# Score matmuls over 64 rows and 128 columns, early expert loads and a plain final gather in an attention and mixture-of-experts kernel

## The edit

- Score matmuls take 64 rows (8 tokens) and 128 columns; `NJ` goes from 4 to 8. `qk` grows from 3,584 to 5,632 floats per partition and is filled by eight loads of 64 KB per chunk instead of four of 128 KB. The order of scores, and with it the order of values and outputs, changes; the outputs of a chunk are gathered by two transfers instead of one.
- Token t of partition p is token `32 p + t` instead of `128 t + p`, so x, out and `ybuf` are read and written in long runs. The two results of a token lie side by side in `ybuf`.
- Value loads are issued four at a time, and the exponential for the token weights comes ahead of them.
- The weights of the first four tiles are loaded once the tile experts are known. After the scatters the rows of two tiles come first, then the metadata, then two more.
- The accumulating transfers at the end are replaced by plain loads into SBUF and two additions on VectorE.
- Several buffers share memory with others.

```diff
-NJ, NG, NS = 4, 32, 4
+NJ, NG, NS = 8, 32, 4
-SETS = NC // 2
+SETS = NC
+SET = NT // SETS
...
-        x_v = x.rearrange("(t p) c -> p t c", p=P)
-        out_v = out.rearrange("(t p) c -> p t c", p=P)
+        x_v = x.rearrange("(p t) c -> p t c", p=P)
+        out_v = out.rearrange("(p t) c -> p t c", p=P)
+        ybuf_v = ybuf[0:NY].rearrange("(p t k) c -> p t k c", p=P, k=TOP)
...
-                sp.dma_start(oT[:, m % 2], o_heads[m].rearrange("(q p x) -> p q x", q=8, p=P)).then_inc(oT_in[m % 2], 16)
+                heads = o_heads[m].rearrange("(r g p x) -> g p r x", r=4, g=2, p=P)
+                for pg in range(2):
+                    sp.dma_start(oT[:, m % 2, 4 * pg:4 * pg + 4], heads[pg]).then_inc(oT_in[m % 2], 16)
...
+            sp.wait_ge(eid_ready, 1)
+            sp.wait_ge(slot_ready, 1)
+            for u in range(RING):
+                load_weights(u)
             write_outputs(NC - 2)
             gather_outputs(NC - 2)
...
-            sp.wait_ge(eid_ready, 1)
             sp.wait_ge(routed, 16 * TOP * NT)
-            sp.dma_start(metas[:], slots_v[:, :, DM:ROW]).then_inc(metas_in, 16)
-            for u in range(RING):
-                load_tile(u)
+            load_slots(0)
+            load_slots(1)
+            sp.dma_start(metas, slots_v[:, :, DM:ROW]).then_inc(metas_in, 16)
+            load_slots(2)
+            load_slots(3)
...
+            for u in range(NU - RING, NU):
+                sp.wait_ge(y_out[u % RING], 16 * (blocks_out(u) + blocks(u)[1]))
             for n in range(SETS):
-                sp.wait_ge(y_added[n], 16 * TOP)
-                sp.dma_start(out_v[:, 2 * n * TB:2 * (n + 1) * TB, :], xt[:, 2 * n * TB:2 * (n + 1) * TB, :]).then_inc(stored, 16)
+                sp.dma_start(y_of[:, SET * n:SET * (n + 1)], ybuf_v[:, SET * n:SET * (n + 1)]).then_inc(y_in[n], 16)
+            for n in range(SETS):
+                sp.wait_ge(y_added, n + 1)
+                sp.dma_start(out_v[:, SET * n:SET * (n + 1), :], xt[:, SET * n:SET * (n + 1), :]).then_inc(stored, 16)
...
-            pool.wait_ge(fc_added, NC)
-            for k in range(TOP):
-                for n in range(SETS):
-                    if k > 0:
-                        pool.wait_ge(y_added[n], 16 * k)
-                    tiles_, rows = slice(2 * n * TB, 2 * (n + 1) * TB), slice(k * N + 2 * n * CH, k * N + 2 * (n + 1) * CH)
-                    pool.dma_start(xt[:, tiles_, :], ybuf[rows].rearrange("(t p) c -> p t c", p=P), accum_op=ALU.add).then_inc(y_added[n], 16)
...
             exps(0, 1)
-            load_values(1)
             act.wait_ge(gexp_in, 3)
             nc.scalar.activation(gm[:, 4, :], gm[:, 3, :], ACT.Exp).then_inc(gexp, 1)
+            load_values(1, range(0, 4))
             for k in range(1, NC):
                 later = k + AHEAD
                 exps(k, 0)
+                load_values(k, range(4, REGIONS))
...
                 if k + 1 < NC:
-                    load_values(k + 1)
+                    load_values(k + 1, range(0, 4))
...
+            hidden(0)
             slot_weights()
             dve.wait_ge(dst_ready, 1)
-            hidden(0)
...
+            for n in range(SETS):
+                tiles_ = slice(SET * n, SET * (n + 1))
+                dve.wait_ge(y_in[n], 16)
+                v.tensor_tensor(xt[:, tiles_], xt[:, tiles_], y_of[:, tiles_, 0], ALU.add).then_inc(y_half, 1)
+                dve.wait_ge(y_half, n + 1)
+                v.tensor_tensor(xt[:, tiles_], xt[:, tiles_], y_of[:, tiles_, 1], ALU.add).then_inc(y_added, 1)
...
-                for s in range(NS):
+                for s in (2 * h, 2 * h + 1):
                     for pg in range(2):
                         for c in range(4):
                             g = (pg * 4 + c) * NS + s
-                            for r in (2 * h, 2 * h + 1):
-                                rows = slice(32 * r, 32 * r + 32)
-                                last = mm(p_s[32 * c:32 * c + 32, r, s * 64:(s + 1) * 64],
+                            for a in range(2):
+                                rows, at = slice(64 * a, 64 * a + 64), s % 2 * NJ * H
+                                last = mm(p_s[32 * c:32 * c + 32, 2 * h + a, at:at + NJ * H],
                                           qk[rows, b, 1 - pg:3 - pg, :, g].rearrange("p a h -> p (a h)"),
                                           qk[rows, b, 3:, :, g].rearrange("p j t -> p (j t)"),
-                                          start=pg == 0, stop=pg == 1, tile_position=(32 * r, 32 * c))
+                                          start=pg == 0, stop=pg == 1, tile_position=(64 * a, 32 * c))
```

More of the change, by code:

```diff
@@ L78, in build @@
         own = sb("own", [P, REGIONS])
-        st = sb("st", [P, NT, 6])
         mean = sb("mean", [P, NT])
@@ L100, in build @@
         eid_i = sb("eid_i", [1, BLOCKS], I32)
-        pick = sb("pick", [P, BLOCKS, E])
-        metas = sb("metas", [P, BLOCKS, E + 1])
-        weighted = sb("weighted", [P, BLOCKS, E])
         slot_of = sb("slot_of", [P, 4, BLOCKS])
@@ L110, in build @@
         xg = sb("xg", [P, RING, SH, DM])
-        xgT = sb("xgT", [DM, RING, ST])
-        ys = sb("ys", [P, RING, SH, DM])
         stage = sb("stage", [P, STAGES, 3, CH])
@@ L125, in build @@
         hT = free[:, 0:RING * HB * ST].rearrange("p (r j n) -> p r j n", r=RING, j=HB)
+        st = dif[:].rearrange("p h r n t -> p (h r n t)")[:, 0:NT * 6].rearrange("p (t k) -> p t k", k=6)
+        xgT = dif[:].rearrange("p h r n t -> p (h r n t)").rearrange("p (r n) -> p r n", r=RING)
+        ys = ex[:].rearrange("p h (r n c) -> p (h r) n c", r=RING // 2, n=SH)
+        spare = stage[:].rearrange("p s k n -> p (s k n)")
+        pick = spare[:, 0:BLOCKS * E].rearrange("p (b e) -> p b e", e=E)
+        metas = spare[:, BLOCKS * E:BLOCKS * (2 * E + 1)].rearrange("p (b e) -> p b e", e=E + 1)
+        y_of = vb[:].rearrange("p b n d x -> p (b n d x)")[:, 0:TOP * NT * DM].rearrange("p (t k c) -> p t k c", k=TOP, c=DM)
         zeros = xg[:].rearrange("p r n c -> p (r n c)")
@@ L139, in build @@
         p_gate = bank[5][:, 0:NT * E]
-        p_s = ps[:, 0:4, 0:NS * NJ * H]
+        p_s = ps[:, 0:4, 0:2 * NJ * H]
         p_o = ps[:, 4:6, 0:NS * REGIONS * VW]
@@ L220, in build @@
         y_out = sems("y_out", RING)
-        y_added = sems("y_added", SETS)
+        y_in = sems("y_in", SETS)
+        y_half = sem("y_half")
+        y_added = sem("y_added")
         stored = sem("stored")
@@ L275, in load_queries_and_keys @@
                 sp.wait_ge(written[m % STAGES], 48 * (m // STAGES + 1))
-                qk_v = qkv[m, 0:2].rearrange("k (j p x) -> j p k x", j=NJ, p=NG)
+                qk_v = qkv[m, 0:2].rearrange("k (j p x) -> j p k x", j=NJ, p=P // NJ)
                 for j in range(NJ):
@@ L310, in _, with load_slots, load_weights @@
                     write_head(later, 2)
-            write_outputs(NC - 2)
-            gather_outputs(NC - 2)
-            def load_tile(u):
+            def load_slots(u):
+                r, (at, n) = u % RING, blocks(u)
+                at_least(sp, xg_tr, u - RING + 1)
+                sp.dma_start(xg[:, r, 0:n], slots_v[:, at:at + n, 0:DM]).then_inc(xg_in[r], 16)
+            def load_weights(u):
                 r, (at, n) = u % RING, blocks(u)
                 e = sp.value_load(eid_i[0:1, at:at + 1], min_val=0, max_val=E - 1)
-                at_least(sp, xg_tr, u - RING + 1)
-                sp.dma_start(xg[:, r, 0:n], slots_v[:, at:at + n, 0:DM]).then_inc(xg_in[r], 16)
                 at_least(sp, y_sum, u - RING + 1)
@@ L322, in _ @@
             sp.wait_ge(eid_ready, 1)
-            sp.wait_ge(routed, 16 * TOP * NT)
-            sp.dma_start(metas[:], slots_v[:, :, DM:ROW]).then_inc(metas_in, 16)
-            for u in range(RING):
-                load_tile(u)
+            sp.wait_ge(slot_ready, 1)
+            for u in range(RING):
+                load_weights(u)
+            write_outputs(NC - 2)
+            gather_outputs(NC - 2)
+            sp.wait_ge(routed, 16 * TOP * NT)
+            load_slots(0)
[3 more added lines that the diff above has]
+            load_slots(3)
             write_outputs(NC - 1)
@@ L329, in _ @@
             for u in range(RING, NU):
-                load_tile(u)
+                load_slots(u)
+                load_weights(u)
+            for u in range(NU - RING, NU):
+                sp.wait_ge(y_out[u % RING], 16 * (blocks_out(u) + blocks(u)[1]))
             for n in range(SETS):
-                sp.wait_ge(y_added[n], 16 * TOP)
-                sp.dma_start(out_v[:, 2 * n * TB:2 * (n + 1) * TB, :], xt[:, 2 * n * TB:2 * (n + 1) * TB, :]).then_inc(stored, 16)
+                sp.dma_start(y_of[:, SET * n:SET * (n + 1)], ybuf_v[:, SET * n:SET * (n + 1)]).then_inc(y_in[n], 16)
+            for n in range(SETS):
+                sp.wait_ge(y_added, n + 1)
+                sp.dma_start(out_v[:, SET * n:SET * (n + 1), :], xt[:, SET * n:SET * (n + 1), :]).then_inc(stored, 16)
```

(43 more changed lines are left out.)

## The computation

```python
xn = _layernorm(x)                                   # [4, 1024, 128]
Q, K, V = (xn @ W.T).reshape(b, s, 16, 8)            # for Wq, Wk, Wv
scores = einsum('bshd,bstd->bsht', Q, K) / sqrt(8)   # 16 x 16 per token
attn = softmax(scores)
a = einsum('bsht,bstd->bshd', attn, V).reshape(b, s, 128) @ Wfc.T
gate = softmax(xn @ Wg + bg)                         # 8 experts
h = relu(xn @ W1 + b1)                               # 128 -> 512 per expert
expert_out = h @ W2 + b2                             # 512 -> 128
top_scores, top_idx = top_k(gate, 2)
f = sum(expert_out[top_idx] * softmax(top_scores))
return x + a + f
```

## Baseline

| what | us |
| --- | --- |
| median of 3 runs (lowest, highest) | 352.78 (351.75, 354.31) |
| profiled execution, its own time | 353.16 |
| its span | 351.3 |
| TensorE busy | 263.6 (75%) |
| score matmuls, busy (2048 records) | 41.1 |
| value matmuls, busy (1024 records) | 35.6 |
| expert matmuls, busy (two lines) | 70.8 + 69.8 |
| row scatters on GpSimd: first start, last start | 77.86, 157.07 |
| weight load of an expert, 578 KB: issue to landing, median | 4.6 |
| load of slot rows, 128 KB: issue to landing, median | 4.7 |

### One profiled run, no edit

How to read it: one execution, slowest core, us unless ns; L and a number is a source line. 1 busy time by engine, 2 the same in 40 slices (tenths; PEclk the granted TensorE clock), 3 DMA queues, 4 the chain that set the end, 5 groups by cost and what they waited for, 6 DMA issues and landing times.

```text
span 351.3 us, 10168 instructions
## 1 busy us (share of the span) xinstructions
PE 263.6 (75%) x4245; PEld 223.5 (64%) x4245; DVE 158.4 (45%) x402; ACT 75.8 (22%) x173; POOL 184.3 (52%) x210
## 2 busy tenths in 40 slices
PE   0399886998998988740599999999999999920000
PEld 0356724776777867730499999999999999920000
DVE  3997453463548745520345445444454454520000
ACT  1135222221300101000123233243243243200000
POOL 6887052457777777771025455446446446358400
PEclk9999655999985869965599999999999999975555
DMA  6997798569786465419967688788788778219998
GB/s 200 384 313 142 158 160 175 85 163 231 170 237 181 137 173 148 122 56 53 297 191 239 220 247 256 246 240 266 231 251 266 240 242 273 98 37 123 179 189 225
DMA packets 103326, 68.89 MB, mean 196 GB/s; under 512 B 64512, under 2 KB 90624, under 8 KB 103280
## 3 DMA queue, kind: packets, MB, share of 16 engines
q1 hardware_dynamic: 87728, 52.52, 56.6%
q0 software_dynamic: 12640, 13.35, 17.2%
q10 hardware_dynamic: 2912, 2.37, 2.8%
HBM read 43.61 MB, written 24.61 MB: 194 GB/s over the span
## 4 chain that ended last, share of the span: by engine, by line
PE 51%; POOL 19%; issue 9%; DMA 7%; DVE 4%; ACTq 2%; SPq 2%; ACT 1%; POOLq 0%
PE ps L995 19%; PE ps L1004 18%; POOL slots L380 17%; PE ps L870 6%; DMA xt<-ybuf 3%; ACTq L535 2%; PE ps L985 2%; PE ps L859 2%; PE ps L885 2%; DMA wb<-in_wpack 1%; DVE xrow L638 1%; DMA xt<-in_x 1%; SPq L318 1%; PE ps L902 1%; PE ps L853 1%
## 5 line engine op out<-in xcount | busy, mean ns | idle before, releaser
L487 POOL DMA_INDIRECT ybuf<-ys,dst_of x71 | 68.0, 957 | 86.7 <-DVE ys L831 72.6
L380 POOL DMA_INDIRECT slots<-xrow,slot x64 | 62.2, 972 | 22.5 <-issue 22.5
L995 PE MATMUL ps<-xgT,wb 128*128 128x256 f32 (+1 forms) x320 | 70.8, 366 | 1.1 <-DMA wb<-in_wpack 1.1
L1004 PE MATMUL ps<-wb,xrow 128*128 128x128 f32 x568 | 69.8, 275 | 0.0
L1004 PEld LDWEIGHTS ps<-wb,xrow 128*128 128x128 f32 x568 | 66.6, 192 | 0.7
L995 PEld LDWEIGHTS ps<-xgT,wb 128*128 128x128 f32 x320 | 54.6, 194 | 7.7 <-DMA wb<-in_wpack 1.5
L593 ACT ACTIVATE xrow<-ps,wb 128x256 f32<-128x256 f32 (+1 forms) x80 | 31.6, 446 | 82.8 <-PE ps L995 82.8
L803 DVE TENSOR_SCALAR xrow<-ps,wb 128x256 f32<-128x256 f32 (+1 forms) x80 | 32.6, 450 | 33.0 <-PE ps L995 33.0
L885 PE MATMUL ps<-qk 32*32 32x64 f32 x2048 | 41.1, 289 | 4.3 <-issue 4.1
L885 PEld LDWEIGHTS ps<-qk 32*32 32x32 f32 x2048 | 33.6, 138 | 15.0 <-issue 13.2
L902 PE MATMUL ps<-vb,etz 128*32 128x72 f32 x1024 | 35.6, 303 | 8.2 <-issue 5.0
(11 more groups left out here) (131 smaller groups left out, 191.2 us busy)
## 6 DMA issues: line engine op xcount, KB each, us to landing
wb<-in_wpack SPq DMA_DIRECT2D x40, 578.0 KB, 4.6
qkv<-stage SPq DMA_DIRECT2D x24, 256.0 KB, 4.5
slots<-xg SPq DMA_DIRECT2D x1, 4795.0 KB, 19.0
qk<-qkv SPq DMA_DIRECT2D x32, 128.0 KB
xt<-ybuf POOLq DMA_DIRECT2D x8, 512.0 KB, 11.7
xg<-slots SPq DMA_DIRECT2D x31, 128.0 KB, 4.7
xt<-in_x SPq DMA_DIRECT2D x4, 512.0 KB, 7.4
vb<-qkv ACTq DMA_DIRECT2D x64, 32.0 KB
```

The lines of the kernel that those rows point to most:

```text
L380: pool.indirect_dma_start(out=slots, out_offset=bass.IndirectOffsetOnAxis(ap=slot[:, k, t:t + 1], axis=0), in_=xrow[:, t, :], in_offset=No ...
L487: pool.indirect_dma_start(out=ybuf, out_offset=bass.IndirectOffsetOnAxis(ap=dst_of[:, at + n:at + n + 1], axis=0), in_=ys[:, u % RING, n, ...
L995: mm(p_h[j][:, 0:n], wb[:, r, w1_at + j * P:w1_at + (j + 1) * P], xgT[:, r, 0:n], start=True, stop=True).then_inc(h_mm, 1)
L1004: last = mm(p_y[u % 2][:, n * DM:(n + 1) * DM], hT[:, r, j, n * P:(n + 1) * P], wb[:, r, w2_at + j * DM:w2_at + (j + 1) * DM], start=(j == ...
```

## Forecast, written ahead of the run

The prediction took a relay of stages as the bound: a chain to the first scatter, 64 scatters, expert matmuls, a tail of transfers. Savings of 6 + 1 + 5 + 11 = 23 us off 353 gave 330 us, range 321 to 339.

## Measured

Faster: a run takes 7.6% less time than it did.

The kernel takes 326.69 us, median of 4 runs (324.71 to 326.91), against 353.11 us before (351.75 to 354.31, 4 runs). The ratio is 0.9245, with a 95% interval from 0.9201 to 0.9288. The profiled execution took 324.71 us, its span is 322.9 us; it is the shortest of the runs. The other executions on record took 326.69 to 327.01 us, so a stretch read from its trace can be some 2 us shorter than in a typical run.

What follows compares the result with a forecast made beforehand.

Steps and rivals of the forecast that it cites:

- three hand-overs: Ahead of the scatters, between scatters and expert matmuls, and at the end: savings there sum to 23 us off 353.
- The tail: Transfers at the end, from 315.2 to 351.3 us: plain loads and stores would take 11 us off.
- the rate: At the end: 4 MB of loads and 2 MB of stores at 270 GB/s, 23 us, plus some 2 us of latency.
- VectorE's additions: At the end: 16 additions of 0.7 us would hide in the loads.
- The hand-over to the experts: From the last scatter's landing to the first hidden matmul: early weight loads and rows first would save 5 us.
- The token weights' exponential: Ahead of the scatters: it stands behind eight value loads, an 8.7 us wait; moving it ahead would save 6 us.
- The wide score matmuls: Ahead of the scatters: 64 records instead of 128 per half head would save 1 us per half, 1 us net.
- The feared way to a slower kernel: During attention: eight loads per head let SyncE's queue set the pace, 20 us return, 360 us; slower 0.05.
- The large term: The transfers at the end: 11 us less.
- the two smaller ones: The exponential ahead of the scatters, 6 us, and the start of the expert matmuls after them, 5 us.
- the one on the matmuls: Score matmuls ahead of the scatters: fewer, wider ones would save 1 us net.

## Review

### Why the prediction was right, and where its steps missed

The forecast was 330 us in a range of 321 to 339 us; 326.69 us were measured. Its frame held: the kernel is a chain of hand-overs, the attention matmuls hide behind the 64 row scatters, the expert stage keeps its length, and savings at three hand-overs add up. The main cause of the gain is the tail: with it put back alone, 16.2 of the 26.4 us are lost again.

- **The tail** was put at 11 us less. With the old tail put back alone the kernel took 342.92 us, so it is worth 16.2 us. The step that missed is the rate: loads and stores were taken at 270 GB/s and some 23 us, plus 2 us of latency. The 6.3 MB moved in 18.8 us, about 335 GB/s, and at 419 GB/s in the best stretch. That plain loads are the faster way was right: the accumulating transfers filled the engines at 178 GB/s. With plain loads but the old runs of 512 bytes, in sixteen loads instead of eight, the kernel took 330.36 us and its tail moved 268 GB/s on average, close to the rate that was taken. So 12.6 of the 16.2 us come from the plain loads in place of the accumulating transfers and GpSimd's queue, and 3.7 us from the longer runs and the fewer loads, which the forecast did not price. It also had VectorE's additions hide in the loads; in the trace they run back to back from 308.0 to 318.7 us and are the chain. The transfer engines are full at the same time (share 1.02 to 1.03), so which of the two sets the pace there was not separated.
- On these rates the Trainium skill (DMA: Bandwidth & Descriptors, Specifications) puts the fabric's ceiling at 435 GB/s, and the 419 GB/s of this trace agrees. The same section gives 512 bytes as the smallest transfer for line rate; here runs of 512 bytes filled the engines at 289 GB/s in loads and 345 GB/s in stores, and the measurement decides.
- **The hand-over to the experts** was put at 5 us less. With it undone alone the kernel took 331.27 us, 4.6 us more, and the stretch from the last row scatter to the last expert scatter went from 148.9 back to 154.6 us. The reason, weights already there and rows first, is what the trace shows. One row was misread: of the 10.7 us between the last scatter's landing and the first hidden matmul, 4.4 us went to issuing the first tile's row load, held in SyncE's queue behind the metadata load, whose own issue took 0.36 us. The first hidden matmul gained 6.8 us (13.0 to 6.2 us after the last scatter's start); about 1 us was given back when the metadata, now behind two row loads, stopped VectorE until 164.5 us, a wait that the forecast did not have.
- **The token weights' exponential** behind eight value loads was put at 6 us. With the old order alone the kernel took 331.63 us, 4.9 us more; the exponential ran at 58.4 instead of 53.9 us.
- **The wide score matmuls** were put at 1 us per half head (half of a chunk's scores), 1 us net. This step failed. With narrow matmuls put back alone the kernel took 326.55 us, no difference. The last two half heads ahead of the scatters take 1.99 us each with 64 records of 128 columns, and 2.08 and 2.35 us with 128 records of 64: as many columns in all, and little less time. Over all 16 half heads the busy time did fall, from 41.1 to 31.7 us or 0.6 us each, but most of that lies behind the first scatter, where the scatters hide it. What the narrow form gains ahead of the scatters, 2 us of shorter clears of the query and key buffer, it loses to a pause of 1.3 us between its matmuls and to a projection of queries, keys and values at half the clock (2.07 us against 1.12 us), which came with wide matmuls too, in the run with the old tail.
- **The feared way to a slower kernel**, SyncE's queue with eight loads per chunk, does show: 5.1 to 8.1 us of issue for eight loads where four took 2.5 to 3.6 us, and 10.1 us in which TensorE waits for them. But these waits all come after the first scatter, attention's last value matmuls end at 145.8 us, and the last scatter starts at 152.9 us, so none of them reaches the end.

The sum, 6 + 1 + 5 + 11 = 23 us, measured 4.9 + 0 + 4.6 + 16.2, about 26 us. The large term was too small by half of itself, the two smaller ones were a little high, and the one on the matmuls was empty. That 330 us came within 3.3 us of the measured time is in part luck: 2.5 us too much in three terms made up for half of the 5.2 us that the tail's term lacked.

### What to carry to other kernels

Look at the rate at which a tail of transfers moves while its engines are full: 178 GB/s of accumulation into SBUF became 289 GB/s of plain loads in short runs and up to 419 GB/s of loads and stores in long ones, with the additions on an idle VectorE, and the new tail was 60% of the gain (16.2 of 26.4 us). Price each hand-over by the wait that ends last there, and undo each part alone to see whether the parts add up; here they did within 1 us. Halving the number of matmuls while doubling their columns need not shorten the kernel: here it took 0.1 to 0.4 us off a half head ahead of the scatters, and the 9.4 us of busy time that it saved in all lay mostly where nothing waited for them.

### What the runs showed of the hardware

- A clear on GpSimd stops some VectorE instructions rather than slowing them: four normalising instructions took 5.36 us beside a clear of 4.79 us, 3.66 us beside one of 3.07 us, and 1.10 us alone; both times they ended 0.65 us after the clear. Others run on: eight statistics instructions took 1.65 us in the changed kernel beside its first clear (2.44 to 7.22 us) and 1.63 us after it. The Trainium skill (SBUF — State Buffer, SBUF: two separate sides) calls the port pair that the two engines share an exclusive lock; for the normalising instructions the trace agrees, as they end at the same distance behind a long clear and a short one.
- A half head of wide score matmuls took the same time at both levels of TensorE's clock: 1.97 us at a granted clock of 0.50 (from 53.68 us with the old tail) and 1.99 us at 1.00. A projection went from 2.07 us at 0.50 to 1.12 us at 1.00. Half heads of narrow matmuls took 2.08 us (at 65.7 us in the kernel before) and 3.95 us (at 95.5 us), both at 1.00. What bounds the score matmuls instead of the clock was not found.
- Between 46 and 50 us the granted clock was 0.50 in both traces with narrow score matmuls and 0.69 to 1.00 in the five with wide ones. In both narrow ones, as in the wide ones, TensorE had been busy without a gap from 36 to 42 us; their mean granted clock in that stretch was already 0.70 and 0.72. From 50 to 54 us it was 0.50 to 0.64 with either form. That the matmuls' form is the reason was not tested.
